# First gate products in passes over first halves and rests; own reciprocals and a reordered last pair of down chunks in the last batch

### What does this kernel compute?

```python
x = L0_attn_hidden_states                       # (8, 512, 512)
x = x + _L0_attn_ref(_layernorm(x), ...)
x = x + _L0_ffn_ref(_layernorm(x), ...)

def _layernorm(x, axis=-1, eps=1e-05):
    m = jnp.mean(x, axis=axis, keepdims=True)
    v = jnp.var(x, axis=axis, keepdims=True)
    return (x - m) / jnp.sqrt(v + eps)

def _L0_ffn_ref(x, gate_w, up_w, down_w, gate_scale, up_scale, down_scale):
    gate = jax.nn.silu(_quantized_matmul(x, gate_w, gate_scale))
    up = _quantized_matmul(x, up_w, up_scale)
    fuse = gate * up
    return _quantized_matmul(fuse, down_w, down_scale)   # weights rounded to float8_e4m3fn
...
scores = jnp.einsum('bqhd,bkhd->bhqk', qf, kf) * SCALE
attn = jax.nn.softmax(scores.astype(jnp.float32), axis=-1).astype(qf.dtype)
out = jnp.einsum('bhqk,bkhd->bqhd', attn, v).reshape(b, s, NH * D_V)
return out @ wo.T
```

### What was edited?

The products of the first chunk (in the last batch, of the first two) are issued as one pass over all first halves and then one over all rests, each behind its own wait. In the last batch the wait for the residual additions stands before chunk 0's first matmul alone, chunk 1 comes first in the first half of the tokens, and the filler products are 9, 3, 6 and 3 where they were 9, 7 and 6. There the last head's reciprocals go to a buffer of their own and are made ahead of a context copy. The last two down chunks of the last batch are issued by token tile in a given order.

```diff
@@ -307,6 +308,8 @@
             if n < N_ROT_FFN:
                 return ROT_FFN[:, n % 2]
             return (ROT_FIRST if isinstance(a, int) and a == 0 else ROT_HEADS)[:, n % 2]
+
+        LAST_DOWNS = [(NF - 2, 0), (NF - 2, 1), (NF - 2, 2), (NF - 1, 0), (NF - 1, 1), (NF - 2, 3), (NF - 1, 2), (NF - 1, 3)]
 
         block = ctx.enter_context(nc.Block())
 
@@ -791,19 +794,21 @@
                     if first:
                         pe.wait_ge(s["f_free"], n)
 
-                def half_gate_up(half, c):
-
+                def first_gates(half, chunks):
+
+                    rounded(2)
                     c0, c1 = 2 * half * P, 2 * half * P + 2 * P
-                    pe.wait_ge(s["xth"], u * NT + c1 // P)
-                    pe.wait_ge(s["xtl"], u * NT + c1 // P)
-                    rounded(2)
-                    for w, dst in ((WG, GBANK(c)), (WU, UBANK(c))):
-                        for k in range(NK):
-                            for p in range(2):
-                                m = pe.matmul(dst[:, c0:c1], lhsT=w[:, c, k, :], rhs=XT[:, p, k, c0:c1],
-                                              start=(k == 0 and p == 0), stop=(k == NK - 1 and p == 1))
-                        if half:
-                            m.then_inc(s["gu"], 1)
+                    for p, made in enumerate(("xth", "xtl")):
+                        pe.wait_ge(s[made], u * NT + c1 // P)
+                        for c in chunks:
+                            if last and c == 0 and half == 0 and p == 0:
+                                pe.wait_ge(s["outr"], B * NH * NT)
+                            for w, dst in ((WG, GBANK(c)), (WU, UBANK(c))):
+                                for k in range(NK):
+                                    m = pe.matmul(dst[:, c0:c1], lhsT=w[:, c, k, :], rhs=XT[:, p, k, c0:c1],
+                                                  start=(k == 0 and p == 0), stop=(k == NK - 1 and p == 1))
+                                if half and p:
+                                    m.then_inc(s["gu"], 1)
 
                 def gate_up(c):
                     n = b * NF + c
@@ -830,6 +835,20 @@
                     if c < NF - 1:
                         m.then_inc(s["dn"], 1)
 
+                def last_downs():
+
+                    pe.wait_ge(s["fh"], b * NF + NF - 1)
+                    pe.wait_ge(s["fl"], b * NF + NF - 1)
+                    for c, t in LAST_DOWNS:
+                        if (c, t) == (NF - 1, 0):
+                            pe.wait_ge(s["fh"], b * NF + NF)
+                            pe.wait_ge(s["fl"], b * NF + NF)
+                        for p in range(2):
+                            m = pe.matmul(SC[:, t, :], lhsT=FU[:, c % 4, p, tile(t)], rhs=WD[:, c, :], start=False,
+                                          stop=(c == NF - 1 and p == 1))
+                        if c == NF - 1 or t == 2:
+                            m.then_inc(s["dn"], 1)
+
                 def keep_warm(n, dst):
 
                     for _ in range(n):
@@ -840,15 +859,13 @@
                     keep_warm(9, SC[:, 2])
                     for t in range(2):
                         x_transposes(u, t, XN2)
-                    keep_warm(7, SC[:, 3])
-                    half_gate_up(0, 1)
-                    pe.wait_ge(s["outr"], B * NH * NT)
-                    half_gate_up(0, 0)
+                    keep_warm(3, SC[:, 3])
+                    first_gates(0, (1, 0))
+                    keep_warm(6, SC[:, 0])
                     for t in range(2, NT):
                         x_transposes(u, t, XN2)
-                    keep_warm(6, SC[:, 0])
-                    half_gate_up(1, 0)
-                    half_gate_up(1, 1)
+                    keep_warm(3, SC[:, 0])
+                    first_gates(1, (0, 1))
                 else:
                     for t in range(NT):
                         if t == 2:
@@ -856,8 +873,8 @@
                             latent("k", 3)
                         pe.wait_ge(s["lat"], (b + 1) * (2 * NT) + (2, 3, 5, 6)[t])
                         x_transposes(u, t, XN2)
-                    half_gate_up(0, 0)
-                    half_gate_up(1, 0)
+                    first_gates(0, (0,))
+                    first_gates(1, (0,))
                 for c in range(1, NF):
                     if c == 1 and not last:
                         pe.wait_ge(s["lat"], (b + 1) * (2 * NT) + 2 * NT)
@@ -868,12 +885,13 @@
                     if not last:
                         if CHUNK_ROT <= c < CHUNK_ROT + N_ROT_FFN:
                             rotated_ahead(b + 1, c - CHUNK_ROT)
-                if not last:
-                    pe.wait_ge(s["gt"], (b + 1) * NF)
-                    absorb(0, (b + 1) * NH)
+                if last:
+                    last_downs()
+                    return
+                pe.wait_ge(s["gt"], (b + 1) * NF)
+                absorb(0, (b + 1) * NH)
                 down(NF - 2)
-                if not last:
-                    absorb(1, (b + 1) * NH + 1)
+                absorb(1, (b + 1) * NH + 1)
                 down(NF - 1)
 
             def batch(b, last, first=False):
@@ -1344,11 +1362,11 @@
                     dve.tensor_scalar(shift[:, t:t + 1], mx[:, t:t + 1], -EXP_SCALE, LN_BOOST, ALU.mult,
                                       ALU.add).then_inc(s["shift"], 1)
 
-            def sums_of_head(g, par):
+            def sums_of_head(g, par, to=rden):
                 dve.wait_ge(s["ex"], NT * g + NT)
                 dve.tensor_scalar(dsum[:], esum[:, par, :], KS * VS * CS, None, ALU.mult).then_inc(s["den"], 1)
                 dve.wait_ge(s["den"], g + 1)
-                dve.reciprocal(rden[:], dsum[:]).then_inc(s["rden"], 1)
+                dve.reciprocal(to[:], dsum[:]).then_inc(s["rden"], 1)
 
             def context(n, cols, src=BC):
 
@@ -1357,11 +1375,11 @@
                 dve.wait_ge(s["cth"], n + 1)
                 split_lo(CT[:, 1, cols], src[:, cols], CS, CT[:, 0, cols]).then_inc(s["ctl"], 1)
 
-            def add_out(g, t, banks=OBANK):
+            def add_out(g, t, banks=OBANK, by=rden):
                 if t == 0:
                     dve.wait_ge(s["rden"], g + 1)
                 dve.wait_ge(s["outp"], g * NT + t + 1)
-                dve.scalar_tensor_tensor(out=XR[:, t, :], in0=banks[t][:, :], scalar=rden[:, t:t + 1],
+                dve.scalar_tensor_tensor(out=XR[:, t, :], in0=banks[t][:, :], scalar=by[:, t:t + 1],
                                          in1=XR[:, t, :], op0=ALU.mult, op1=ALU.add).then_inc(s["outr"], 1)
 
             def head_step(i, b, par, ahead=True, chunk=None, part=None, weights=False, rot=None):
@@ -1418,7 +1436,7 @@
                 ch = Chain(dve, "ln_chain", u * LN_N)
 
                 def residual(t):
-                    add_out(g, t, OBANK_END)
+                    add_out(g, t, OBANK_END, rden_end)
 
                 def stats(t):
                     dve.wait_ge(s["outr"], g * NT + t + 1)
@@ -1446,10 +1464,10 @@
                     context(n - 1 + half, cols[half], VBANK_END[0][half])
                 for t in range(2):
                     add_out(g - 1, t, OBANK_END)
+                sums_of_head(g, 1, rden_end)
                 context(n + 1, cols[0], VBANK_END[1][0])
                 for t in range(2, NT):
                     add_out(g - 1, t, OBANK_END)
-                sums_of_head(g, 1)
                 residual(0)
                 residual(1)
                 stats(0)
```

More of the change, by code:

```diff
@@ L132, in build @@
         rden = sb("rden", [P, NT], F32)
+        rden_end = sb("rden_end", [P, NT], F32)
         ARENA_B = 109056
```

### What does the profiler show before the change?

One profiled execution on the slowest core, in us unless ns is written; L12 is line 12 of the kernel. 1 busy time (PEld: TensorE's weight loads), 2 busy tenths in 40 slices (PEclk: granted clock), 3 DMA queues, 4 the chain that ended last, 5 costly groups with the idle time before them and its releaser, 6 DMA issues.

```text
span 2234.5 us, 34916 instructions
## 1 busy us (share of the span) xinstructions
PE 2207.6 (99%) x10978; PEld 1027.0 (46%) x10978; DVE 1553.8 (70%) x3227; ACT 1061.2 (47%) x2336; POOL 1005.1 (45%) x697
## 2 busy tenths in 40 slices
PE   7999999999999999999999999999999999999998
PEld 5444544445444454444544445444454445444454
DVE  6888886777477764777648775587755877467773
ACT  5676564554255542555335553355433554344532
POOL 4657465452355524454244642536334363343322
PEclk9999999999999999999999999999999999999999
DMA  8767436563165631756217561365614564155530
GB/s 264 165 121 149 98 71 137 103 124 56 25 147 105 123 55 29 148 106 123 47 41 148 104 122 29 69 127 107 116 25 106 106 115 92 27 103 107 106 64 19
DMA packets 703800, 219.42 MB, mean 98 GB/s; under 512 B 685520, under 2 KB 685776, under 8 KB 702672
## 3 DMA queue, kind: packets, MB, share of 16 engines
q1 hardware_dynamic: 703696, 218.09, 48.1%
HBM read 40.78 MB, written 8.39 MB: 22 GB/s over the span
## 4 chain that ended last, share of the span: by engine, by line
PE 92%; DVE 3%; DMA 1%; ACT 1%; SPq 1%; issue 1%; POOL 0%; DVEq 0%; ACTq 0%; POOLq 0%
PE bank L816 13%; PE bank L289 11%; PE bank L290 11%; PE bank L291 11%; PE scores L826 7%; PE scores L289 5%; PE scores L290 5%; PE scores L291 5%; PE scores L629 5%; PE bank L640 4%; PE bank L641 4%; PE bank L642 4%; PE scores L626 3%; PE bank L803 1%; PE bank L655 1%; DVE arena L1364 1%
## 5 line engine op out<-in xcount | busy, mean ns | idle before, releaser
L1632 POOL TENSOR_TENSOR arena<-arena 128x1024 f16<-128x1024 f32 x256 | 545.4, 2131 | 620.1 <-ACT arena L1015 620.0
L1013 ACT ACTIVATE arena<-scores,shift 128x512 f32<-128x512 f32 x512 | 357.3, 698 | 536.3 <-DVE shift L1344 496.1
L1364 DVE SCALAR_TENSOR_TENSOR arena<-bank,rden,arena 128x512 f32<-128x512 f32 x512 | 350.7, 744 | 136.4 <-PE bank L291 135.0
L1342 DVE TENSOR_REDUCE mx<-scores 128x1 f32<-128x512 f32 x512 | 352.5, 688 | 20.0 <-PE scores L291 16.2
L1015 ACT ACTIVATE arena<-scores,shift 128x512 f16<-128x512 f32 x512 | 358.6, 700 | 0.0
L816 PE MATMUL bank<-arena,WFF 128*128 128x512 f16 x1392 | 313.5, 379 | 0.3 <-DVE arena L1516 0.3
L1694 POOL TENSOR_TENSOR arena<-arena 128x512 f16<-128x512 f32 x96 | 114.3, 1191 | 257.0 <-ACT arena L1088 257.0
L816 PEld LDWEIGHTS bank<-arena,WFF 128*128 128x128 f16 x1392 | 136.1, 98 | 163.1 <-DVE arena L1516 1.0
L289 PE MATMUL bank<-WVO,arena 128*128 (+1 forms) x512 | 194.2, 379 | 3.0 <-DVE arena L1356 1.6
L1145 DVE SCALAR_TENSOR_TENSOR arena<-bank,arena 128x512 f16<-128x512 f32 (+1 forms) x263 | 176.2, 670 | 29.0 <-ACT arena L1006 24.4
L629 PE MATMUL scores<-arena 128*128 128x512 f16 x512 | 195.3, 382 | 0.0
(11 more groups left out here) (152 smaller groups left out, 3471.9 us busy)
## 6 DMA issues: line engine op xcount, KB each, us to landing
arena<-arena SPq DMA_TRANSPOSE x712, 3.2
arena<-w_ffn SPq DMA_DIRECT2D x24, 384.0 KB, 3.5
arena<-x SPq DMA_DIRECT2D x8, 1024.0 KB, 5.5
out<-arena SPq DMA_DIRECT2D x32, 256.0 KB, 2.0
arena<-x SPq DMA_DIRECT2D x14, 512.0 KB, 4.5
WVO<-w_o SPq DMA_DIRECT2D x4, 1024.0 KB, 6.0
arena<-w_nope SPq DMA_DIRECT2D x4, 768.0 KB, 14.5
arena<-down_scale SPq DMA_DIRECT2D x8, 256.0 KB, 3.3
```

The costliest lines, as they stand in the source:

```text
L1013: act.activation(P32[:, t, :], SC[:, t, :], ACT.Exp, scale=EXP_SCALE, bias=shift[:, t:t + 1], accum_out=esum[:, par, t:t + 1]).then_inc(s[ ...
L1342: dve.tensor_reduce(mx[:, t:t + 1], SC[:, t, :], AX_X, ALU.max).then_inc(s["mxr"], 1)
L1364: dve.scalar_tensor_tensor(out=XR[:, t, :], in0=banks[t][:, :], scalar=rden[:, t:t + 1], in1=XR[:, t, :], op0=ALU.mult, op1=ALU.add).then_ ...
L1632: pool.tensor_tensor(PL[:, par, two, :], P32[:, two, :], PH[:, par, two, :], ALU.subtract).then_inc(s["pl"], 1)
```

### How fast was the old version?

| what | before |
|---|---|
| median of 3 runs | 2237.89 us |
| profiled execution | 2236.31 us |
| its span in the trace | 2234.5 us |
| TensorE (PE) busy | 2207.6 us, 99% |
| VectorE (DVE) busy | 1553.8 us, 70% |
| ScalarE (ACT) busy | 1061.2 us, 47% |
| GpSimd (POOL) busy | 1005.1 us, 45% |
| mean granted clock of TensorE | 0.999 |
| share of TensorE in the chain that ended last | 92% |

### What happened to the run time?

About level: a run takes 0.13% less time than it did.

The changed kernel took 2234.31 us (median of 20 runs, 2233.08 to 2235.61), the kernel before beside it 2237.65 us (20 runs, 2236.17 to 2239.01): ratio 0.9987, 95% interval 0.9981 to 0.9993, about 3.3 us (1.6 to 4.3 us) faster. Of all the executions in this document two, one with the passes in the earlier batches alone and one of the kernel before beside it, took about 2580 us at a mean granted clock of 0.85; without them these two medians would be 2235.89 and 2237.18 us.

What follows compares the result with a forecast made beforehand. The prediction took TensorE to bound the kernel; 1.3 us up to chunk 3's gates plus 0.43 us at the last down products made about 1.7 us, giving 2236.2 us, range 2235.1 to 2237.4.

Steps and rivals of the forecast that it cites:

- the seven earlier batches: First gate products before the last batch: TensorE has no wait for VectorE's rests, so the two passes change nothing.
- the passes and the earlier reciprocals up to chunk 3's gates: Last batch, up to chunk 3's gate products: about 1.3 us of the first gates' lead is left.
- the last down chunks: End of last batch: token tile 0's last down product becomes the 16th instead of the 18th, saving 0.43 us.
- the start of tanh of chunk 0: Last batch: first gate complete only about 0.6 us earlier, 2170.0 for 2170.6; tanh, products and split step from there.
- The transposes of tiles 2 and 3: Last batch, after the first gates: transposes, then waiting for VectorE's norm, follow about 0.8 us earlier.
- the gate products behind them: Last batch, second gates, behind the transposes of tiles 2 and 3: end about 1.9 us earlier.
- TensorE's gates of chunk 3: Last batch: started at 2178.40, they wait for chunk 2's product, ending near 2177.1 instead of 2177.7.
- The reciprocals alone: Last head of the last batch: reciprocals move into idle time, making VectorE about 0.4 us earlier.
- The rival: Last batch's first gates: fewer fillers halve the clock, +5.6 us net, 2243.5 us; held unlikely, slower given 0.02.

### Why was the prediction wrong in size?

I forecast 2236.2 us (2235.1 to 2237.4), 1.7 us faster and all of it in the last batch; measured were 2234.31 us, 3.3 us less than the kernel before beside it. The direction was right, the size was half. The interval of the measured gain, 1.6 to 4.3 us, just reaches down to the forecast 1.7 us.

**The step that failed, and the main cause of the gain that I left out: the seven earlier batches.** The prediction said that TensorE runs through their first gate products with no wait for VectorE's rests, so that the two passes change nothing there. With the passes in those seven batches alone, and the last batch as before, the kernel took 2235.99 us for 2237.19 us, 1.20 us less (3.6 us less to 0.7 us more at 95%), more than the last batch's passes, the reciprocals or the down chunks brought alone. By its trace two things make it up.

- *A hidden wait of 0.08 us in each of the six batches of the loop, 0.5 us together, less 0.09 us that the first batch loses.* The list of TensorE's waits has none for these products, since a matmul's modelled end covers the gap. The weight loads show it: between the token halves they paused for 0.17 us, until 0.12 us behind the end of VectorE's rests, and the 32 products took 3.74 us. With the passes, 16 of them need only the first halves, the rests are ready in time, and they take 3.66 us. From head 13 of one batch to the next batch's first head it was 137.68 to 137.70 us before and 137.60 to 137.61 us after. The passes also make the first chunk's gate complete four products later; in the first batch TensorE then waits 0.42 us for 0.29 us at chunk 3's gates, and the stretch took 141.48 us for 141.39 us.
- *A wait of 0.5 us in batch 1 (the second of the eight) that is missing with the new order, 0.7 us with what follows from it.* In all four traces with the old order in the earlier batches (the kernel before, the reciprocals alone, the down chunks alone, the passes in the last batch alone) the issue of one transpose in batch 1 took 2.2 us for 1.25 us, and TensorE waited 0.5 us for that transpose. In all four with the new order the long issue came 4 to 6 us later, on a transpose that TensorE had time for, and there was no wait. The stretch took 44.3 to 44.5 us in the first four and 43.7 to 43.8 us in the others. Nothing in the rows of before pointed to it, and that it fell out this way is luck. It is also the weaker of the two: one execution of each kernel was traced, and a wait of the same kind in the last batch (0.58 to 0.92 us) stands in six of the eight traces, with either order. That the new order takes the wait in batch 1 away in every execution, and by what way, is not shown.

**The last batch: mechanism right, one term too large.** The prediction had 1.3 us for the passes and the earlier reciprocals up to chunk 3's gates, and 0.43 us for the last down chunks. Counted from the last head's last maxima (VectorE's row maxima, which the change does not touch), the traces have 1.02 and 0.38 us, 1.35 us in all to the end of the span. The step that was too large is the start of tanh of chunk 0: I reckoned 0.6 us earlier, it was 27.65 - 27.28 = 0.37 us. The transposes of tiles 2 and 3 came 0.83 us earlier, as forecast (0.8 us). But the gate products behind them now start when ScalarE's copies of these transposes end, 24.88 us behind the maxima for 26.58 us before: 1.70 us earlier, where I had 1.9 us. Of this lead 12 products, 12 x 0.11 = 1.3 us, go to the new order itself, in which chunk 0's gate is complete with the 20th product of the group and no longer with the 8th; so 0.4 us reach tanh. The rest came as forecast: TensorE's gates of chunk 3 had 0.7 us of slack behind chunk 2's product, used it up, and then hung on that product. That is why TensorE's lead of 1.7 us at the end of the first gates (28.4 us behind the last maxima for 30.1 us) shrank to 1.02 us two chunks later.

**The parts.** The reciprocals alone moved the first gates of the last batch 0.45 us earlier (I had 0.4) and gave 2236.78 us for 2237.13 us. The new order of the down chunks alone took 0.42 us off in the trace (I had 0.43), at 2236.46 us for 2237.13 us. The passes in the last batch alone took 0.43 us off in the trace, at 2236.89 us for 2237.19 us. None of these three medians is clear of the scatter by itself.

**The rival.** I had named, as the way to a slower time, that fewer filler products (3 for 7 ahead of the first gates) would let TensorE's clock fall. They did not: the granted clock was 1.00 in all stretches from 2120 to 2223 us in both traces. The Trainium skill, page "TensorE: Matmul & The Clock Gate", section "What's actually happening", has the clock pass at half rate or at full depending on how busy TensorE has been; neither trace has the half rate in this stretch.

**The size of the whole.** What can be named in the traces is 0.4 + 0.7 + 1.35 = about 2.5 us. The whole change with its new buffer in another place measured 2.61 us less, the change itself 3.3 us (1.6 to 4.3). The remaining 0.8 us lies within the scatter and has no cause shown. No part of the gain is seen to come from the new buffer's 16 bytes, which shift all other addresses: the same change with no address shifted took 2234.52 us, against 2234.31 us.

**The range.** It was set by one trace's arithmetic. The profiled execution of before was among the fastest of its kernel (2236.31 us, where the median of 20 timed ones is 2237.65 us), and executions scatter by 0.6 to 0.8 us; a range of 1.1 us downwards did not allow for a miss in any term.

### What carries over to other kernels?

Where a fast engine is said to be busy throughout, look at its weight loads around a changed wait: a gap in them that ends with another engine's instruction is a wait, even if the row says "issue" and the list of waits has none. Price such gaps by the number of stages that repeat them; 0.08 us in each of six batches was worth as much here (0.5 us) as the passes in the last batch (0.43 us). Then look at every stage on its own, also at what a new order finishes later: in the first batch the same passes cost 0.09 us. Compare two traces by stretches that begin at an instruction which neither version changed, for two profiled executions of the same program can differ by more than the change is worth.

### What did the runs show of the hardware?

A small operation of VectorE in the setup took as long as GpSimd's operation beside it. The scaling of three columns took 0.15 to 0.17 us in three of the eight traces and 3.3 to 4.5 us in the other five. In the timelines of VectorE and GpSimd of after:

```profile
16.84 4.50 DVE L1598 TENSOR_SCALAR ncol<-ncol 128x3 f32<-128x3 f32 x1
```

```profile
16.77 4.54 POOL L1727 TENSOR_TENSOR WFF<-WFF,arena 128x2048 f32<-128x2048 f32 x1 [16.31 <-DMA WFF<-w_k]
```

In all five, VectorE's operation started while GpSimd's ran and ended 0.02 to 0.03 us after it. In two of the other three a later scaling, of 12 columns, met GpSimd's operation instead and took 4.4 us in place of 0.17 us; in the trace of before VectorE had started all of them when GpSimd's began (at 17.05 us), and none was held. Not every operation is held: with only the down chunks changed, a 128x512 operation of VectorE just ahead ran from 15.37 to 16.05 us in its usual 0.68 us, with GpSimd's running from 14.74 to 19.25 us. In the seven traces with such a hold the setup ended (first `maxima`) 40.0 to 40.1 us behind VectorE's last scaling, whether that ended at 19.6 or at 21.7 us: a good part of the scatter from 59.6 to 61.8 us is made there.

The long issues of transposes in batch 1 fall together with instruction traffic. The DMA part of the profile of before, for the microsecond from 380, has one packet of the queue that carries instructions (queue, kind: packets, MB, share of 16 engines; below it the transpose with its median us to landing):

```profile
q1 hardware_dynamic: 595, 0.15, 273.1%
q8 instruction: 1, 0.02, 9.2%
...
arena<-arena SPq DMA_TRANSPOSE x1, 4.3
```

A packet of the same size stands in the microsecond from 385 with the passes in the earlier batches alone, where the issue at 385.72 is the long one:

```profile
q8 instruction: 1, 0.02, 8.9%
```

In all eight traces the packet and the long issue of this stretch lie within about 1 us of each other (378 to 380 with the old order, 384 to 385 with the new one). That the packet holds up the transpose was not tested, and why a new order on TensorE moves it by 4 to 6 us stays open. The Trainium skill, page "Perfetto Trace Analysis", section "Summary: the profiler window per engine type", says that a DMA row of a hardware queue covers the waiting for a lock, the making of descriptors and the semaphore increments of the issuing engine, and not the movement of the data. The trace agrees: the issue's row is 2.20 us long, and the median from issue to landing in that microsecond is 4.3 us.
